# Both output projections of a token tile in turn, in one pass over the tiles

### What does this kernel compute?

```python
xn = layernorm(x)                                  # x: 8 x 2048 x 2048 float32
# attention: 16 heads of 128, causal
q, k, v = (xn @ Wq.T + bq), (xn @ Wk.T + bk), (xn @ Wv.T + bv)   # split in heads
probs = softmax(where(causal, q @ k.T / sqrt(128), -inf))
attn = (probs @ v) @ Wo.T + bo                     # heads joined again before Wo
# mixture of 8 experts, two for each token
vals, idx = top_k(xn @ router_w + router_b, 2)
w = softmax(vals)
combined = sum over the two of w * silu(xn @ expert_w[e] + expert_b[e])
y = xn + combined @ proj_w + proj_b
ffn = norm_w * y / sqrt(mean(y * y) + 1e-6)
return x + attn + ffn
```

### What does the change do?

The last stage becomes one pass. For each tile TensorE makes the product with proj_w and then that with Wo, and the transposes for the next tile stand behind the first group of the second product. GpSimd adds the normalised rows straight to x + bo in SBUF, so z is neither stored nor loaded. The sum of squares is no longer made by ScalarE but by VectorE's batch-norm statistics, in four pieces, from mean and variance. y1, y2, cT and cat have one buffer each instead of two, yb two instead of three. Both proj_w and Wo are cast to bf16 in DRAM during the second stage, four pieces in each phase, and all 16 are loaded as bf16 into W when the last phase is done.

```diff
     dxg = internal("xg", [NS, 128, D], BF16)
     dqk = internal("qk", [2 * NH, 128, S], BF16)
     dv = internal("v", [S, D], BF16)
-    dpo = internal("po", [8, 128, 2 * D], BF16)
+    dpo = internal("po", [16, 128, 2 * D], BF16)
     dy = internal("y", [NS * 128, D], BF16)
     dcat = internal("cat", [NH, 128, S], BF16)
-    dz = internal("z", [S, D], F32)
...
-    es_b = ExitStack()
-    yb = [sb(f"yb{i}", [128, D], F32, es_b) for i in range(3)]
     es_e = ExitStack()
-    y1 = [sb(f"y1{i}", [128, D], BF16, es_e) for i in range(2)]
-    y2 = [sb(f"y2{i}", [128, D], BF16, es_e) for i in range(2)]
+    yb = [sb(f"yb{i}", [128, D], F32, es_e) for i in range(2)]
+    cat = sb("cat_s", [128, NH * 256], BF16, es_e)
+    y1 = sb("y1", [128, D], BF16, es_e)
+    y2 = sb("y2", [128, D], BF16, es_e)
     tmp = sb("tmp", [128, D], F32, es_e)
     comb = sb("comb", [128, D], BF16, es_e)
-    cT = [sb(f"cT{i}", [128, D], BF16, es_e) for i in range(2)]
-    junk = sb("junk", [128, D], BF16, es_e)
+    cT = sb("cT", [128, D], BF16, es_e)
+    xb = [sb(f"xb{i}", [128, D], F32, es_e) for i in range(2)]
     nwb = sb("nwb", [128, D], BF16, es_e)
     pbb = sb("pbb", [128, D], BF16, es_e)
+    bob = sb("bob", [128, D], BF16, es_e)
     es_e.close()
-    es_f = ExitStack()
-    cat = [sb(f"cat{i}", [128, NH * 256], BF16, es_f) for i in range(2)]
-    xf, zf = [], []
-    for i in range(2):
-        xf.append(sb(f"xf{i}", [128, D], F32, es_f))
-        zf.append(sb(f"zf{i}", [128, D], F32, es_f))
-    es_f.close()
-    es_b.close()
...
-                q.wait_ge(d_po, 16 * 8)
-                for j in range(8):
+                q.wait_ge(d_po, 16 * 16)
+                for j in range(ND):
                     q.wait_ge(p_w, PHASES * ND - ND + j + 1)
-                    q.dma_start(out=W[j][:], in_=dpo[j]).then_inc(d_pw, 16)
+                    q.dma_start(out=W[j][:], in_=dpo[j]).then_inc(d_pw if j < 8 else d_wo, 16)
         def cat_load(b):
-            q.dma_start(out=three(cat[b % 2].ap(), 256),
-                        in_=dcat[:, :, b * 256:(b + 1) * 256].rearrange("h d t -> d h t")
-                        ).then_inc(d_cat[b % 2], 16)
+            q.dma_start(out=three(cat.ap(), 256),
+                        in_=dcat[:, :, b * 256:(b + 1) * 256].rearrange("h d t -> d h t")).then_inc(d_cat, 16)
         def x_load(t):
-            q.dma_start(out=xf[t % 2][:], in_=dx[t * 128:(t + 1) * 128, :]).then_inc(d_xf[t % 2], 16)
-        def z_load(t):
-            q.dma_start(out=zf[t % 2][:], in_=dz[t * 128:(t + 1) * 128, :]).then_inc(d_zf[t % 2], 16)
-        def z_store(t):
-            q.wait_ge(v_z, t + 1)
-            q.dma_start(out=dz[t * 128:(t + 1) * 128, :], in_=yb[t % 3][:]).then_inc(s_z[t % 3], 16)
-        for t in range(NT - 2):
-            z_store(t)
-        q.wait_ge(v_comb, NT)
+            q.dma_start(out=xb[t % 2][:], in_=dx[t * 128:(t + 1) * 128, :]).then_inc(d_xb[t % 2], 16)
         q.wait_ge(s_ot[0], 16 * NH * 4)
         q.wait_ge(s_ot[1], 16 * NH * 4)
         cat_load(0)
-        cat_load(1)
         x_load(0)
-        q.wait_ge(p_c, 2 * NT)
-        q.wait_ge(p_prj, (NT - 1) * NC4)
-        q.wait_ge(s_z[0], 16)
-        z_load(0)
-        z_store(NT - 2)
-        z_store(NT - 1)
-        for r in range(3):
-            q.wait_ge(s_z[r], 16 * ((NT + 2 - r) // 3))
         x_load(1)
-        z_load(1)
-        for t in range(1, NT + 1):
-            q.wait_ge(v_out, t * NC4)
-            q.dma_start(out=dout[(t - 1) * 128:t * 128, :], in_=zf[(t - 1) % 2][:]
-                        ).then_inc(s_out[(t - 1) % 2], 16)
-            if t + 1 < NT:
-                x_load(t + 1)
-                q.wait_ge(s_out[(t - 1) % 2], 16 * ((t + 1) // 2))
-                z_load(t + 1)
-            if t % 2 == 0 and t // 2 + 1 < 8:
-                q.wait_ge(p_o, t * NC4)
-                cat_load(t // 2 + 1)
+        for t in range(NT):
+            if t % 2 and t + 1 < NT:
+                q.wait_ge(p_o, (t + 1) * NC4)
+                cat_load((t + 1) // 2)
+            q.wait_ge(v_out, (t + 1) * NC4)
+            q.dma_start(out=dout[t * 128:(t + 1) * 128, :], in_=xb[t % 2][:]).then_inc(s_out[t % 2], 16)
+            if t + 2 < NT:
+                q.wait_ge(s_out[t % 2], 16 * (t // 2 + 1))
+                x_load(t + 2)
...
-            q.wait_ge(p_moe, c * NS + 2)
-            for k in range(2):
-                q.dma_start(out=dpo[2 * c + k], in_=dpw[2 * c + k], max_dma_last_dim=2048).then_inc(d_po, 16)
+            for k in range(4 * c, 4 * c + 4):
+                q.wait_ge(p_moe, c * NS + 2 + 8 * (k % 4))
+                q.dma_start(out=dpo[k], in_=dpw[k] if k < 8 else dwo[k - 8], max_dma_last_dim=2048).then_inc(d_po, 16)
         for r in range(3):
             q.wait_ge(s_y[r], 16 * ((NM + 2 - r) // 3))
         def rows(t):
-            for y, d_y, sl in ((y1, d_y1, sl1), (y2, d_y2, sl2)):
-                q.indirect_dma_start(out=y[t % 2][:], out_offset=None, in_=dy[:, :],
+            for y, sl in ((y1, sl1), (y2, sl2)):
+                q.indirect_dma_start(out=y[:], out_offset=None, in_=dy[:, :],
                                      in_offset=bass.IndirectOffsetOnAxis(ap=sl[:, t:t + 1], axis=0)
-                                     ).then_inc(d_y[t % 2], 16)
+                                     ).then_inc(d_y, 16)
         def residual(t):
-            q.dma_start(out=yb[t % 3][:], in_=dxn[t * 128:(t + 1) * 128, :]).then_inc(d_yb[t % 3], 16)
+            q.dma_start(out=yb[t % 2][:], in_=dxn[t * 128:(t + 1) * 128, :]).then_inc(d_yb[t % 2], 16)
         def with_bias(t):
-            q.wait_ge(d_yb[t % 3], 16 * (t // 3 + 1))
-            q.tensor_tensor(yb[t % 3][:], yb[t % 3][:], pbb[:], ALU.add).then_inc(g_y0, 1)
+            q.wait_ge(d_yb[t % 2], 16 * (t // 2 + 1))
+            q.tensor_tensor(yb[t % 2][:], yb[t % 2][:], pbb[:], ALU.add).then_inc(g_y0, 1)
+        def input_bias(t):
+            q.wait_ge(d_xb[t % 2], 16 * (t // 2 + 1))
+            q.tensor_tensor(xb[t % 2][:], xb[t % 2][:], bob[:], ALU.add)
         rows(0)
-        rows(1)
         q.wait_ge(a_o, NSTEP // 2)
         residual(0)
         q.wait_ge(s_ot[0], 16 * NH * 4)
         q.wait_ge(s_ot[1], 16 * NH * 4)
         q.dma_start(out=pbb[:], in_=dpb.partition_broadcast(128)).then_inc(d_pb, 16)
+        residual(1)
         q.dma_start(out=nwb[:], in_=dnw.partition_broadcast(128)).then_inc(d_nw, 16)
-        residual(1)
-        residual(2)
+        q.dma_start(out=bob[:], in_=dbo.partition_broadcast(128)).then_inc(d_bo, 16)
         q.wait_ge(d_pb, 16)
         with_bias(0)
+        q.wait_ge(d_bo, 16)
+        input_bias(0)
         for t in range(NT):
             if t + 1 < NT:
+                q.wait_ge(v_comb, t + 1)
+                rows(t + 1)
                 with_bias(t + 1)
+            q.wait_ge(v_z, t + 1)
+            q.drain()
+            q.tensor_tensor(xb[t % 2][:], xb[t % 2][:], yb[t % 2][:], ALU.add).then_inc(g_zx, 1)
+            q.drain()
             if t + 2 < NT:
-                q.wait_ge(v_comb, t + 1)
-                rows(t + 2)
-            if t >= 1 and t + 2 < NT:
-                q.wait_ge(s_z[(t - 1) % 3], 16 * ((t - 1) // 3 + 1))
                 residual(t + 2)
-            if t < 8:
-                q.wait_ge(p_w, PHASES * ND - 8 + t + 1)
-                q.dma_start(out=W[8 + t][:], in_=dwo[t], max_dma_last_dim=2048).then_inc(d_W[8 + t], 16)
-        q.wait_ge(d_bo, 16)
-        for t in range(NT):
-            q.wait_ge(d_zf[t % 2], 16 * (t // 2 + 1))
-            q.tensor_tensor(zf[t % 2][:], zf[t % 2][:], bob[:], ALU.add)
-            q.wait_ge(d_xf[t % 2], 16 * (t // 2 + 1))
-            q.drain()
-            q.tensor_tensor(zf[t % 2][:], zf[t % 2][:], xf[t % 2][:], ALU.add).then_inc(g_zx, 1)
+            if t + 1 < NT:
+                input_bias(t + 1)
...
+        def begin_projection(n):
+            if n >= 6:
+                t, c = divmod(n - 6, 2 * NC4)
+                if c < NC4:
+                    q.wait_ge(v_prj, t * NC4 + c + 1)
+                else:
+                    q.wait_ge(v_out, t * NC4 + c - NC4 + 1)
         comb_transposes(0)
         q.wait_ge(d_pw, 16 * 8)
         for t in range(NT):
             q.wait_ge(v_c, t + 1)
             q.wait_ge(a_c, t + 1)
             for c in range(NC4):
-                n = t * NC4 + c
-                if c == 2 and t + 1 < NT:
-                    comb_transposes(t + 1)
-                if n >= 6:
-                    q.wait_ge(v_prj, n - 5)
+                n = t * 2 * NC4 + c
+                begin_projection(n)
                 for j in range(ND):
-                    mm = q.matmul(psE[n % 6][:, :], cT[t % 2][:, j * 128:(j + 1) * 128], pw_rows(j, c),
+                    mm = q.matmul(psE[n % 6][:, :], cT[:, j * 128:(j + 1) * 128], pw_rows(j, c),
                                   start=j == 0, stop=j == ND - 1)
                 mm.then_inc(p_prj, 1)
-        for j in range(8, ND):
```

(121 more changed lines are left out.)

### What does the profiler show before the change?

How to read it: one execution, slowest core, us unless ns; L and a number is a source line. 1 busy time by engine, 2 the same in 40 slices (tenths; PEclk the granted TensorE clock), 3 DMA queues, 4 the chain that set the end, 5 groups by cost and what they waited for, 6 DMA issues and landing times.

```text
span 2869.6 us, 42583 instructions; the slowest of 8 cores (2817.3 to 2869.6 us)
## 1 busy us (share of the span) xinstructions
PE 2399.5 (84%) x13154; PEld 1236.5 (43%) x13390; DVE 1107.9 (39%) x2165; ACT 924.8 (32%) x1751; POOL 422.6 (15%) x276
## 2 busy tenths in 40 slices
PE   5699899999994799666997568986679968789999
PEld 3344344444442444433544344444345534334444
DVE  4420011111114534666345664446645454454211
ACT  3311111111113433555334553345544343332000
POOL 0022001011000000100001000010000024543665
PEclk8899888999996799766997769995689969899999
DMA  8929366678639355991658925559645468855876
GB/s 225 237 42 95 84 155 150 162 166 191 164 90 188 81 154 173 175 156 31 170 173 164 176 58 136 171 152 170 111 106 164 136 219 215 216 176 191 279 268 216
DMA packets 281297, 458.21 MB, mean 160 GB/s; under 512 B 56032, under 2 KB 215424, under 8 KB 267776
## 3 DMA queue, kind: packets, MB, share of 16 engines
q0 software_dynamic: 109472, 164.72, 32.9%
q1 hardware_dynamic: 153184, 282.36, 32.5%
q10 hardware_dynamic: 18432, 8.40, 1.1%
HBM read 441.28 MB, written 124.82 MB: 197 GB/s over the span
## 4 chain that ended last, share of the span: by engine, by line
PE 58%; DMA 15%; DVE 7%; issue 6%; ACT 6%; DVEq 4%; ACTq 1%; SPq 1%; POOL 1%; another core or an unknown queue 0%; POOLq 0%
PE psM L721 17%; PE psG L672 14%; PE psE L836 8%; PE psP L761 4%; PE psG L641 4%; ACT pr L1163 4%; PE psO L778 4%; PE psS L744 3%; DMA xgr<-xn_rows,idx 2%; DVEq L988 2%; DMA v<-gst 2%; PE psE L821 2%; DMA y<-y,sl 2%; DVE nmax L984 2%; DMA yb<-xn_rows 2%
## 5 line engine op out<-in xcount | busy, mean ns | idle before, releaser
L721 PE MATMUL psM<-W,xgt 128*128 x2428 | 587.5, 382 | 29.5 <-DVE ys L1019 17.3
L1163 ACT ACTIVATE pr<-psS,nmax 128x1024 bf16<-128x1024 f32 (+7 forms) x384 | 330.0, 859 | 450.7 <-DVE nmax L984 389.5
L672 PE MATMUL psG<-xnT,wr 128*128 128x512 bf16 x2006 | 461.9, 393 | 2.8 <-issue 0.4
L761 PE MATMUL psP<-cb_s,pr 128*128 128x128 bf16 x2176 | 230.1, 254 | 189.6 <-DVE pt L1028 120.6
L721 PEld LDWEIGHTS psM<-W,xgt 128*128 128x128 bf16 x2496 | 239.4, 98 | 300.4 <-issue 53.3
L984 DVE TENSOR_REDUCE nmax<-psS 128x1 f32<-128x1024 f32 (+7 forms) x256 | 252.7, 987 | 252.3 <-PE psS L748 181.9
L672 PEld LDWEIGHTS psG<-xnT,wr 128*128 128x128 bf16 x2048 | 204.1, 100 | 249.2 <-issue 68.5
L761 PEld LDWEIGHTS psP<-cb_s,pr 128*128 128x128 bf16 x2176 | 170.0, 114 | 252.0 <-issue 233.1
L821 PE MATMUL psE<-W,cT 128*128 128x512 bf16 x1000 | 237.9, 398 | 41.6 <-ACT cT L1213 40.4
L641 PE MATMUL psG<-wr,xnT 128*128 128x512 bf16 x994 | 247.1, 409 | 23.1 <-ACT gst L1106 10.7
L778 PE MATMUL psO<-pt,vt 128*128 128x256 bf16 x1024 | 191.4, 350 | 70.7 <-ACT pt L1174 59.0
(11 more groups left out here) (125 smaller groups left out, 2044.9 us busy)
## 6 DMA issues: line engine op xcount, KB each, us to landing
xgt<-xg SPq DMA_DIRECT2D x156, 512.0 KB, 4.1
W<-ew POOLq DMA_DIRECT2D x64, 1024.0 KB, 57.3
xg<-xgst SPq DMA_DIRECT2D x39, 512.0 KB, 6.5
y<-ys SPq DMA_DIRECT2D x156, 128.0 KB, 4.1
xt<-x SPq DMA_DIRECT2D x16, 1024.0 KB, 9.6
wr<-wqk POOLq DMA_DIRECT2D x8, 2048.0 KB, 24.0
qk<-gst SPq DMA_DIRECT2D x128, 128.0 KB
yb<-xn_rows POOLq DMA_DIRECT2D x16, 1024.0 KB, 6.0
```

The lines of the kernel that those rows point to most:

```text
L672: mm = q.matmul(psG[n % 5][:, :], wr[chunk % 3][:, j * 512 + hl * 128:j * 512 + (hl + 1) * 128], xnT[:, j * S + nk * 512:j * S + (nk + 1) ...
L721: mm = q.matmul(psM[m % 2][:, :], xgt[m % 3][:, j * 128:(j + 1) * 128], W[j][:, bass.ds(place[m], 512)], start=j == 0, stop=False)
L761: mm = q.transpose(psP[:, u * 128:(u + 1) * 128], pr[g % 2][:, (8 * k + u) * 128:(8 * k + u + 1) * 128], ident)
L1163: q.activation(pr[b][:, lo:hi], psS[:, o:o + hi - lo], AF.Exp, bias=nmax[:, 2 * b + half:2 * b + half + 1], accum_out=rsum[:, 2 * b + half ...
```

### How fast was the old version?

| | us |
|---|---|
| median of 3 runs (2867.83 to 3014.51) | 2885.92 |
| the profiled execution | 2871.2 |
| its span, on the slowest core | 2869.6 |
| spans of the 8 cores | 2817.3 to 2869.6 |
| busy: TensorE / VectorE / ScalarE / GpSimd | 2399.5 / 1107.9 / 924.8 / 422.6 |
| matmuls of the first pass (line 821), busy | 237.9 |
| idle of TensorE just before them | 41.6 |
| matmuls of the second pass (line 836), busy | 220.1 |
| idle of TensorE just before them | 1.1 |

### Faster or slower?

Change in run time: +1.9%.

The kernel got slower: the ratio to the kernel before is 1.0189, with a 95% interval from 1.0117 to 1.0261. Some executions of either kernel ran with the cores of one die at a lower clock, so the medians (2965.82 us now, 2876.88 us before, four runs each) say less than the ratio, which leaves those out and goes by the 2895.29 and 2932.55 us of the changed kernel. The profiled execution took 2895.29 us, with spans from 2849.7 to 2893.7 us on the 8 cores.

What follows compares the result with a forecast made beforehand. The prediction took a per-tile loop through GpSimd to bound the last stage: first eviction near 2375 us, fourteen loops of 33 us and a tail of about 48 us end near 2885 us; it predicted 2900 us, range 2860 to 2945.

Steps and rivals of the forecast that it cites:

- The loop: Last stage, per tile: one turn through GpSimd and VectorE takes 33 us against TensorE's 29, so TensorE waits some 4 us.
- What is to be won: Last stage, about 513 us: at the second half's pace about 448 us plus 17 of transposes, so at most about 45 us.
- The start: Beginning of the last stage: first eviction near 2375 us, from which the fourteen loops are counted.
- The tail: End of the last stage, after the fourteen loops: about 48 us.
- The earlier load of both weights is off this path: Loading both weights earlier is off the last stage's per-tile loop path; no time was added for it.
- The other side: Last stage: with z and Wo gone gathers land in 5 us, loop falls to TensorE's 29 us, kernel ends near 2845 us.
- the end: End of the kernel's span: near 2885 us, 15 us later than before the change.
- The likeliest time: Whole kernel: 2900 us, range 2860 to 2945; within 2% 0.82, slower by over 2% 0.14, faster by over 2% 0.04.

### Why was the prediction right on the time and incomplete on the cause?

**The main cause.** The changed kernel is 1.9% slower (1.2 to 2.6%) for two reasons that add up. The larger, 23.8 us: the last stage, now one pass, took 542.4 us instead of 518.6 us, because it closes a loop through GpSimd once per tile, 32.4 us in the mean, where TensorE needs 28.5 us. GpSimd waits for the normalised rows, adds them to x, adds the next output bias, and only then gathers the next rows, with a single buffer for them. It was shown by moving only the gather, one turn earlier, with no new buffer: the mean loop fell to 28.4 us and the last stage to 481.3 us, TensorE was busy for 390 us of 395 us in the middle of the stage, and the kernel took 0.9887 of the time of before. Of those 61 us the fourteen loops gave back 55 us and the start, where the first such gather moved too, 17 us, while the tail grew by 11 us. The smaller, 18.3 us: the eight extra casts of Wo in the second stage (attention and experts) hold up the experts' transfers, 1488.2 us against 1469.9 us; without them the stage took 1473.1 us, while the last stage stayed at 545.9 us. Together that is 42.1 us in the mean of the cores.

**The loop (right).** The forecast added up the operations of one turn to 33 us for each tile and expected TensorE to wait about 4 us in each; TensorE stood still for 44 us in the fourteen loops, 3.2 us in each. In the changed kernel's chain of waits the first and the fourteenth normalisation stand at 2398.45 and 2824.50 us on the slowest core, 32.8 us apart per tile. With one more GpSimd pass of 4.1 us put into it the mean loop grew from 32.4 to 36.5 us, so it was the chain that set the pace.

**What is to be won (right, as a bound).** The forecast read from the second half of the kernel before that at TensorE's full pace at most about 45 us could come back; its figures, 513 us less 448 and 17 us, give 48 us. With the gather moved the last stage is 37.3 us shorter than before (481.3 against 518.6 us).

**The start (size off).** The first eviction was forecast near 2375 us, with no working given, and came at 2390.74 us. GpSimd could gather the second tile's rows only after the output-bias row had landed, and could ask for the bias rows only after the last store of the heads' outputs had. Both transfers were slow, as the chain of waits of the changed kernel shows (start us, us, what):

```profile
2345.20 8.63 DMA cat<-ot
...
2355.94 19.27 DMA bob<-bo
```

On the slowest core of before that store took 1.6 us and the bias row of the first projection 5.4 us. In the changed kernel the last of the 16 loads of weights landed 6.6 us after the last stage began, and on every core the store landed within 2.5 us behind it. That the loads hold the store up is what this suggests; no run moved them alone.

The tail was forecast as 48 us and measured 44 us from the first eviction of the last tile but one.

**"The earlier load of both weights is off this path" (wrong).** This is the step of the prediction that failed. The forecast put the earlier casts and loads of both weights at nothing. But the casts are on the path of the second stage: all six traced kernels that cast both weights (16 casts) needed between 1488.2 and 1511.5 us there, the two that cast proj_w alone (eight) 1469.9 and 1473.1 us. The kernel before with nothing but the casts and loads moved ahead needed 1489.3 us, and its last stage did not gain but lost: 526.9 us instead of 518.6 us, with the first eviction 21.1 instead of 14.2 us after the stage began. The sum of the prediction had a zero where 18 us belong.

**The other side (fell).** The strongest way to the other side was gathers that land in 5 us instead of the about 9 us reckoned with, which would have brought the loop to TensorE's pace. Even with the traffic of z and Wo gone they took 6.6 us in the median on the slowest core, from the issue of each; a gather is two such issues, one after the other.

**Why the end still came out near (in part luck).** The profiled span was forecast near 2885 us and is 2893.7 us. Two things met: the casts' 18 us were missing from the sum, and the first stage, whose work the change leaves as it was, was 14.7 us shorter in this execution than in the one of before. So on the slowest core the last stage began at 2345.63 us, as if the casts had cost nothing (2345.50 us before). The likeliest time was put at 2900 us, 0.5% above the 2885.92 us of the kernel before; the measured ratio is nearer to 2%. The two executions that the ratio goes by, 2895.29 and 2932.55 us, lie within the stated 2860 to 2945 us.

### What carries over to other kernels?

When stages are merged, walk once round the new loop in the order of each in-order engine: an engine that is busy for less than half of the time can set the pace if it must finish one tile before it may ask for the data of the next, and issuing the request right where its buffer falls free took no further buffer here. Work that is moved ahead into another stage has to be priced there, in that stage's own waits for transfers, not written off as hidden. And when two stages changed, compare stage by stage over all cores: here the spans alone showed 24 us on the slowest core where the stages showed 42 us in the mean.

### What did the runs show of the hardware that was not expected?

Eight more casts, each writing 1 MB of bf16 from 2 MB of float32, cost 15 us of the second stage (1488.2 against 1473.1 us without them), although the DMA engines' mean share on core 0 was only 0.66 in that stage before and 0.70 with them. Issued four at a time they cost more still, 1511.5 us. The Trainium skill's page "DMA: Bandwidth & Descriptors", section "Queues, rings and completion order", says that each DMA engine serves its queues in turn, a packet at a time; by that rule a transfer on one queue would land later while another queue is busy. The traces agree as far as they go: waits for the experts' rows on core 0 rose from 4.1 to 20.6 us. No run here shows the order of the packets.

The normalisation on VectorE (128x2048 float32, two inputs in SBUF) took 2.35 us in every tile of the changed kernel, where the loop keeps it apart from GpSimd's passes, and 3.31 us in the mean before. With the gather moved one turn earlier, one of them started at 2395.50 us, while a bias addition of GpSimd ran from 2394.62 to 2398.69 us, and took 5.34 us: about the 3.2 us that were left of that pass and its own 2.35 us less 0.2. In the kernel before, on core 0, one that began with 2.64 us of a GpSimd pass left took 4.79 us, by the same sum. The Trainium skill's page "SBUF — State Buffer", section "Who interferes with whom", says that a VectorE instruction with two SBUF inputs contends with a GpSimd instruction that reads SBUF, and that the contention is an exclusive lock; by that rule the one would wait for the end of the other, and the trace agrees within 0.2 us.
